# Half-width TensorE products, statistics by bn_aggr and a moved padding weight in a four-stage fused transformer kernel

## The chip, the cores and the metric

The program runs on one core of one Trainium2 chip, in one launch. The metric is the device time of one execution in microseconds. The engines are written as in the profile: PE is TensorE's matmul, PEld its weight load, DVE is VectorE, ACT is ScalarE, POOL is GpSimd, SP is SyncE.

## The reference

The input is 128 images of 3x64x64 and 128 texts of 77 tokens with 64 features. Each image gives 16 tokens, so that every batch element has T = 93 tokens of D = 64 features. Four layers with a residual follow. In short:

```python
h = concat([patches(x) @ W.T + b, txt], axis=1)           # (128, 93, 64)
h = h + window_attention(layernorm(h))                    # 8 heads of 8, windows of 64 keys
h = h + moe(layernorm(h))      # 8 experts 64->256->64, gelu, the best 2 by the gate
h = h + rwkv_mix(layernorm(h)) # k, v, r; exp(k), decay matrix, cumulative sums, quotient, Wo
h = h + mlp_moe(layernorm(h))  # shared MLP + 4 experts 64->128->64->64, the best 2
```

Attention goes over windows of 64 tokens, so the second window has 29 real tokens and 35 padded ones, whose key is the bias alone; the softmax sums over all 64.

## The kernel before, in words

The residual `k.H` lies in SBUF for the whole kernel, tokens in partitions: [93, 128 batch elements, 64]. Work goes in NG = 32 groups of GB = 4 batch elements (N = 372 token columns). Four stages run one after the other, each over all 32 groups: `embed_and_attend` (a), `mix_experts` (e), `mix_time` (t) and `mix_mlps` (m); the names of tiles and lines begin with the stage's letter. Within a stage each engine has its own instruction stream, written out by hand as a function `steps(i, p)` that works on several groups at once (for instance PE turns group i+3, multiplies for i+2 and projects i), run by the helper `pipeline` in loops unrolled by four. Engines wait for one another by semaphores alone. So the order on each engine is the order of the text, and nothing moves it.

What the change and the prediction touch:

- **Norm** (all stages). DVE takes statistics of each of the four batch elements with `bn_stats` (L209), which gives mean, count and squared deviations apart for even and odd elements. `Norm.aggregate` combines them in four small DVE instructions over the whole group: L223 and L225 (sum and difference of the halves), L229 (square), L235 (variance). POOL makes the inverse root (L247, L251), DVE centres (L260) and scales (L272), the float32 result is cut into two float16 parts (L284 or L294, L302), and PE turns these so that features lie in partitions (`Norm.turn`, L310: per batch element one float16 transpose, 93 rows to 128 columns).
- **Stage a, PE.** Order of a step: queries and keys (L619), turning of the probabilities (L639, L643), values (L560), gathering (L658, L663), scores (L572, L576), `turn`, and the projection: the bias by two float16 products 96 columns wide (L587, L589), then for each of four batch elements one float32 product for tokens 0 to 63 (L594, 64 columns wide) and one for the other 32 (L596, 32 columns wide). ACT then places the keys (L715) from L619's result; POOL masks them (L814). At the end of its step ACT copies what was gathered (L771), for which the projection waits.
- **Stage a, padding.** DVE multiplies the exponential of the one padded key by 35 (`weigh_padding`, L874) between ACT's exponential (L751) and the sum (L883).
- **Stage e, PE.** Per group 16 chunks of first-layer products (L1158: a float16 high and low weight, 128 columns wide, 372 token columns), 8 spreads of the gate's weights (L1169, 128 wide), second-layer products in 4 batches of 4 chunks (L1179: float32, two halves of 64 columns side by side), biases (L1188), `turn_outputs` (L1200: two float32 transposes, 93 wide) and the gate's own product (`Gate.multiply`, L981: 8 products 93 wide with 8 token columns moving), `Gate.turn` (L1109). Each batch of L1179 stands between two L1169.
- **Stage m, PE.** The same kinds: first layers L1571 (128 wide), second layers L1588 (two halves of 64) and L1591 (128), spreads L1600 (128), third layer L1612, L1617, L1621 (halves of 64), `turn_outputs` L1632 (93 wide) and `Gate.multiply` L981. All spreads write one PSUM bank, so that the second waits for DVE's use of the first (L1744).

In a product "128 columns wide" says how many columns of the stationary operand are loaded; that number is also the count of PSUM partitions written. The program gives each product a tile of the array: [128, 64] for widths over 32 and up to 64, [128, 32] for up to 32, [128, 128] above. A float32 product that is no transpose is two MATMUL records in the trace, a float16 product or a transpose one.

Of the kernel before, what the change touches and what calls it, by code (L numbers as in the profile page):

```python
# [8 lines left out]
ALU = mybir.AluOpType  # L9
# [6 lines left out]
D = 64  # L16
# [3 lines left out]
GB = 4  # L20
# [95 lines left out]

class Core:


    def __init__(self, nc, ctx):  # L120
# [8 lines left out]
        self.both = self.sb("means_squares", [T, 2, GB, 2])  # L129
        self.apart = self.sb("means_apart", [T, 2, GB])  # L130
        self.apart2 = self.sb("means_apart_squared", [T, 2, GB])
        self.var = self.sb("variances", [T, 2, GB])
# [21 lines left out]
    def half(self, i):  # L154

        return self.bank[i][:, :].bitcast(F16)

# [5 lines left out]
class Norm:  # L163
# [33 lines left out]
    def stats(self, dve, g, p, batches=range(GB)):  # L197
# [4 lines left out]
        if 0 in batches:  # L202

            n.two_ago(dve, lambda m: m.mv, g, lambda h: AGG * h + 2)
            if n is not self:

                dve.wait_ge(self.added, g + 1)
# [3 lines left out]
    def aggregate(self, dve, g, p, parts=range(3)):  # L211


        k, even, odd = self.k, 1, 4
        n, g = self.owner(g)
        if not n:
            return
        st = k.stats[:, p, :, :]
        if 0 in parts:
            dve.wait_ge(n.bn, GB * g + GB)  # L220

            n.two_ago(dve, lambda m: m.xc, g, lambda h: h + 1)
            self.nc.vector.tensor_tensor(k.both[:, p, :, :], st[:, :, even:even + 2], st[:, :, odd:odd + 2],  # L223
                                         ALU.add).then_inc(n.mv, 1)
            self.nc.vector.tensor_tensor(k.apart[:, p, :], st[:, :, even], st[:, :, odd],  # L225
                                         ALU.subtract).then_inc(n.mv, 1)
        if 1 in parts:
            dve.wait_ge(n.mv, AGG * g + 2)
            self.nc.vector.scalar_tensor_tensor(k.apart2[:, p, :], k.apart[:, p, :], 0.25, k.apart[:, p, :],  # L229
                                                ALU.mult, ALU.mult).then_inc(n.mv, 1)  # L230
        if 2 in parts:
            dve.wait_ge(n.mv, AGG * g + 3)

            n.two_ago(dve, lambda m: m.eps, g, lambda h: h + 1)
            self.nc.vector.scalar_tensor_tensor(k.var[:, p, :], k.both[:, p, :, 1], 1.0 / D, k.apart2[:, p, :],  # L235
                                                ALU.mult, ALU.add).then_inc(n.mv, 1)

    def root(self, pool, g, p):
# [8 lines left out]
        self.nc.gpsimd.tensor_tensor(k.vareps[:, p, :], k.var[:, p, :], k.eps[:, :], ALU.add).then_inc(n.eps, 1)  # L247
# [6 lines left out]
    def centre(self, dve, g, p):  # L254
# [4 lines left out]
        dve.wait_ge(n.mv, AGG * g + 1)  # L259
        self.nc.vector.scalar_tensor_tensor(k.xc[:, p, :, :], k.both[:, p, :, 0:1].broadcast_to([T, GB, D]), -0.5,  # L260
# [44 lines left out]
    def turn(self, pe, g, p, out):  # L305

        k = self.k
        pe.wait_ge(self.lo, g + 1)
        for b in range(GB):
            last = self.nc.tensor.transpose(out[:, b * TE:b * TE + T], k.xs[:, p, b, :], k.ch("identh")[0:T, 0:T])  # L310
        last.then_inc(self.tr, 1)
# [177 lines left out]
def embed_and_attend(k, *inputs):  # L489
# [8 lines left out]
    with ExitStack() as ctx:  # L498
# [17 lines left out]
        ot = k.sb("a_ot", [128, 2, 384])  # L516
        S0, SW, TA, TB_, O, QK, XV = 0, 2, 3, 4, 5, 6, 7
# [8 lines left out]
        SETS = 6  # L526
# [25 lines left out]
        def _(pe):  # L552
# [11 lines left out]
            def scores(g, p):  # L564
# [3 lines left out]
                for q in range(2):  # L568
# [3 lines left out]
                    nc.tensor.matmul(bank[S0 + q][:, :], qd[:, p, q, 0:2 * WIN],  # L572
                                     km[:, p, q, :, 0:WIN], start=True, stop=True).then_inc(s_s, 1)
# [7 lines left out]
            def project(g, p):  # L581
                if not exists(g):
# [4 lines left out]
                nc.tensor.matmul(bank[TB_][0:TP, 0:GB * D], k.ch("onesh"), k.hi["pb"][:, :].unsqueeze(1).broadcast_to([128, GB, D]),  # L587
                                 start=True, stop=False)
# [1305 lines left out]
```

## Time and profile before

| what | value |
|---|---|
| time, median of 3 runs | 1213.39 us (1213.17 to 5447.44) |
| profiled execution, own time | 1213.65 us |
| its span, first to last instruction | 1211.8 us |
| mean granted clock of TensorE | 0.971 |
| PE busy, share of the span | 1069.9 us, 88% |
| DVE busy | 997.0 us, 82% |
| ACT busy | 757.9 us, 63% |
| POOL busy | 535.0 us, 44% |

The three runs hold one of 5447.44 us; the median is not touched by it. Busy time is an average over four stages whose limits differ, so it is read stage by stage.

### The profile page before, as it was taken

How to read it: one execution, taken by the hardware profiler on the slowest of the kernel's cores; microseconds unless marked ns; L12 is line 12 of the kernel's file. 1: busy time of each engine (PE TensorE's matmuls, PEld its weight loads, DVE VectorE, ACT ScalarE, POOL GpSimd, SP SyncE). 2: the span in 40 equal slices, each digit the busy share in tenths (PEclk: the TensorE clock that was granted, in tenths of full speed). 3: DMA queues.
4: the chain of work that ended last, by engine and by line, in shares of the span. 5: the costliest groups of instructions: out<-in, count | busy, mean ns of one | idle time of the engine just before them, and what ended most of it. 6: DMA issues, size and time to landing. Idle time of an engine off the chain costs nothing. (4 is left out here: it accounts for less than half of the span.)

```text
span 1211.8 us, 34237 instructions
## 1 busy us (share of the span) xinstructions
PE 1069.9 (88%) x9474; PEld 672.7 (56%) x9474; DVE 997.0 (82%) x3522; ACT 757.9 (63%) x1971; POOL 535.0 (44%) x975
## 2 busy tenths in 40 slices
PE   2788888888877999999999999997777779999997
PEld 1355444444444666666666666666566635455553
DVE  1888999999996887878878788877999968888884
ACT  1476777777773666666666666664444447777774
POOL 1766777777762222222222222214555524444442
PEclk9699999999997999999999999998999979999999
DMA  5600000000000000000000000000000000000000
GB/s 187 227 6 6 1 0 0 0 0 0 1 2 1 2 2 2 0 1 1 1 1 1 1 1 1 2 2 1 1 0 0 1 1 16 15 13 16 13 15 18
DMA packets 6750, 16.87 MB, mean 14 GB/s; under 512 B 2630, under 2 KB 5606, under 8 KB 5862
## 3 DMA queue, kind: packets, MB, share of 16 engines
q1 hardware_dynamic: 6080, 15.69, 3.9%
q8 instruction: 33, 0.54, 0.2%
q14 instruction: 61, 0.50, 0.1%
q10 hardware_dynamic: 576, 0.13, 0.0%
HBM read 12.25 MB, written 3.05 MB: 13 GB/s over the span
## 5 line engine op out<-in xcount | busy, mean ns | idle before, releaser
L1291 DVE TENSOR_TENSOR e_weighed<-e_hidden,bank 128x372 f32<-128x372 f32 x512 | 272.9, 534 | 53.0 <-PE bank L1169 24.5
L1242 ACT ACTIVATE e_hidden<-bank,consts 128x372 f32<-128x372 f32 x512 | 256.8, 573 | 82.2 <-PE bank L1158 82.1
L1179 PE MATMUL bank<-e_weighed,consts 128*64 128x186 f32 x2048 | 191.2, 328 | 0.7
L302 POOL TENSOR_TENSOR norm_parts<-normed,norm_parts 93x256 f16<-93x256 f32 x128 | 87.3, 682 | 187.4 <-DVE norm_parts L284 184.6
L1158 PE MATMUL bank<-e_xt,w_hi 128*128 128x372 f16 x512 | 163.0, 323 | 0.0
L1158 PE MATMUL bank<-e_xt,w_lo 128*128 128x372 f16 x512 | 162.8, 322 | 0.0
L1179 PEld LDWEIGHTS bank<-e_weighed,consts 128*64 128x64 f32 x2048 | 134.9, 136 | 43.4 <-issue 16.9
L251 POOL TENSOR_TENSOR rstd<-var_eps,neghalf 93x4 f32<-93x4 f32 x128 | 129.3, 1010 | 10.0
L247 POOL TENSOR_TENSOR var_eps<-variances,eps 93x4 f32<-93x4 f32 x128 | 28.4, 222 | 227.4 <-DVE variances L235 226.9
L814 POOL TENSOR_TENSOR a_kmask<-a_k,consts 128x752 f32<-128x752 f32 x64 | 91.4, 1449 | 53.7 <-ACT a_k L715 53.7
L209 DVE BATCH_NORM_STATS2 stats<-residual 93x6 f32 (+1 forms) x512 | 84.1, 211 | 20.2 <-DMA residual<-tokens 19.8
L823 POOL TENSOR_TENSOR a_e<-a_e,a_rsum 128x512 f32<-128x512 f32 (+1 forms) x96 | 89.9, 951 | 11.2 <-DVE a_rsum L891 11.2
L572 PE MATMUL bank<-a_kmask,a_q 128*128 128x512 f32 x128 | 67.0, 647 | 25.0 <-ACT a_q L726 22.8
L1169 PE MATMUL bank<-e_wt,consts 128*128 128x372 f16 x256 | 83.6, 328 | 3.0 <-DVE e_weighed L1291 3.0
L1682 ACT ACTIVATE m_h<-bank,consts 128x372 f32<-128x372 f32 x96 | 54.9, 571 | 36.0 <-PE bank L1588 18.5
L272 DVE TENSOR_TENSOR normed<-centred,rstd 93x256 f32<-93x256 f32 x128 | 63.9, 499 | 13.1 <-POOL rstd L251 9.8
L1158 PEld LDWEIGHTS bank<-e_xt,w_lo 128*128 128x128 f16 x512 | 50.4, 98 | 29.1 <-issue 0.6
L1158 PEld LDWEIGHTS bank<-e_xt,w_hi 128*128 128x128 f16 x512 | 50.3, 98 | 23.6 <-issue 0.5
L294 ACT ACTIVATE norm_parts<-normed 93x256 f16<-93x256 f32 x96 | 39.7, 413 | 36.8 <-DVE normed L272 36.6
L1736 DVE TENSOR_SCALAR m_h<-bank,consts 128x372 f32<-128x372 f32 x64 | 38.7, 605 | 28.4 <-PE bank L1571 27.2
L223 DVE TENSOR_TENSOR means_squares<-stats 93x8 f32<-93x8 f32 x128 | 59.4, 464 | 1.8
L1502 DVE RECIPROCAL t_inv<-t_den 93x256 f32<-93x256 f32 x32 | 56.0, 1749 | 0.1
(217 smaller groups left out, 2690.1 us busy)
## 6 DMA issues: line engine op xcount, KB each, us to landing
pixels<-in_x SPq DMA_DIRECT2D x4, 1536.0 KB, 8.6
out<-residual SPq DMA_DIRECT2D x32, 93.0 KB
residual<-in_txt SPq DMA_DIRECT2D x2, 1232.0 KB
consts<-in_f SPq DMA_DIRECT2D x1, 2446.5 KB, 23.2
consts<-in_f SPq DMA_DIRECT2D x1, 500.5 KB, 3.9
residual<-tokens SPq DMA_DIRECT2D x12, 32.0 KB, 2.1
consts<-in_f SPq DMA_DIRECT2D x1, 376.0 KB, 14.8
residual<-tokens ACTq DMA_DIRECT2D x4, 32.0 KB, 3.2
```

The lines of the kernel that those rows point to most:

```text
L209: self.nc.vector.bn_stats(k.stats[:, p, b, :], k.H[:, rows(g, b), :]).then_inc(n.bn, 1)
L251: self.nc.gpsimd.tensor_tensor(k.rstd[:, p, :], k.vareps[:, p, :], k.neghalf[:, :], ALU.pow).then_inc(n.rstd, 1)
L272: self.nc.vector.tensor_tensor(k.xn[:, p, :, :], k.xc[:, p, :, :], k.rstd[:, p, :].unsqueeze(2).broadcast_to([T, GB, D]), ALU.mult).then_i ...
L302: self.nc.gpsimd.tensor_tensor(k.xs[:, p, :, D:2 * D], k.xn[:, p, :, :], k.xs[:, p, :, 0:D], ALU.subtract).then_inc(n.lo, 1)
L572: nc.tensor.matmul(bank[S0 + q][:, :], qd[:, p, q, 0:2 * WIN], km[:, p, q, :, 0:WIN], start=True, stop=True).then_inc(s_s, 1)
L814: nc.gpsimd.tensor_tensor(km[:, p, q, :, :], ks[:, p, q, :].unsqueeze(1).broadcast_to([128, HEADS, T + 1]), k.c("hmask").unsqueeze(2).broa ...
L823: nc.gpsimd.tensor_tensor(e, e, rs[:, p, part, :].unsqueeze(2).broadcast_to([128, HEADS, w]), ALU.mult).then_inc(s_p, 1)
L1158: last = nc.tensor.matmul(bank[HB + c % 4][:, 0:N], w[:, c * 128:(c + 1) * 128], xt[:, r, :], start=m == 0, stop=m == 1)
L1169: nc.tensor.matmul(bank[WB + e % 2][:, 0:N], sel[:, e, :], gate.wt[:, p, :], start=True, stop=True).then_inc(s_wb, 1)
L1179: last = nc.tensor.matmul(bank[YB][s * D:(s + 1) * D, 0:N // 2], w2[:, c, :], wh[:, c % RING, s * (N // 2):(s + 1) * (N // 2)], start=c == ...
L1242: nc.scalar.activation(hid[:, c % RING, :], bank[HB + c % 4][:, 0:N], ACT.Gelu, bias=b1[:, c:c + 1], scale=1.0 / WS0).then_inc(s_g, 1)
L1291: nc.vector.tensor_tensor(wh[:, c % RING, :], hid[:, c % RING, :], bank[WB + c // 2 % 2][:, 0:N], ALU.mult).then_inc(s_z, 1)
```

## The change

It has five parts.

1. Products that were 93, 96 or 128 columns wide in stages a, e and m are cut in two: columns 0 to 63, and the rest. A product of 128 becomes two of 64 (L1158, L1169, L1571, L1591, L1600, L572, and the turns L310 and L1109 in stages a, e and m, which become plain products that write float32). A product of 93 becomes one of 64 and one of 29 (L981, L1200, L1632). The projection's bias of 96 becomes 64 and 32 (L587, L589), and its eight float32 products stay 64 and 32, written by one loop. Stage t keeps its widths, as do L639, L643, L560 and L658.
2. `bn_aggr`, one instruction for each batch element, takes the place of L223 to L235; the waits stand ahead of it (`aggregate_after`). Centring waits for all four.
3. The padded keys are counted in a spare column of `a_e1`: ACT writes exp(score/scale + log 34) there with one more small activation ahead of its exponential, DVE's `weigh_padding` goes, and the sum takes one column more.
4. In stage t DVE takes `bn_stats` one group earlier and at the end of its step, and the aggregation at its head.
5. The output of gathering lies as 4 x 96 columns instead of 2 x 128 + 2 x 64.

```diff
+def halves(m=128):
+    return slice(0, D), slice(D, m)
...
+    def aggregate(self, g, p):
...
+        for b in range(GB):
+            self.nc.vector.bn_aggr(k.meanvar[:, p, b, :], k.stats[:, p, b, :]).then_inc(n.mv, 1)
...
+    def turn_by_halves(self, pe, g, p, out):
...
+        for b in range(GB):
+            for s in halves():
+                last = self.nc.tensor.matmul(out[s, b * T:(b + 1) * T], k.xs[:, p, b, s], k.ch("identh")[0:T, 0:T],
+                                             start=True, stop=True)
...
-                nc.tensor.matmul(bank[TB_][0:TP, 0:GB * D], k.ch("onesh"), k.hi["pb"][:, :].unsqueeze(1).broadcast_to([128, GB, D]),
-                                 start=True, stop=False)
...
+                for m, w in enumerate((k.hi["pb"], k.lo["pb"])):
+                    for t in halves(TP):
+                        nc.tensor.matmul(bank[TB_][t, 0:GB * D], k.ch("onesh")[:, t],
+                                         w[:, :].unsqueeze(1).broadcast_to([128, GB, D]), start=m == 0, stop=m == 1)
...
+                    for t in halves(TP):
+                        last = nc.tensor.matmul(bank[TB_][t, b * D:(b + 1) * D], ot[:, p, b * TP:(b + 1) * TP][:, t],
...
+                if part == 2:
+                    nc.scalar.activation(e1[:, p, :, W1K], e1[:, p, :, W1Q], ACT.Exp, bias=others[:, :],
+                                         scale=SCALE).then_inc(s_pad, 1)
+                    act.wait_ge(s_pad, g + 1)
...
-                last = self.nc.tensor.matmul(out[0:T, b * self.E:(b + 1) * self.E], xt[:, b * T:(b + 1) * T],
-                                             w[:, 0:self.E], start=m == 0, stop=m == 1)
+                for s in halves(T):
+                    last = self.nc.tensor.matmul(out[s, b * self.E:(b + 1) * self.E], xt[:, b * T:(b + 1) * T][:, s],
+                                                 w[:, 0:self.E], start=m == 0, stop=m == 1)
...
-                    last = nc.tensor.matmul(bank[HB + c % 4][:, 0:N], w[:, c * 128:(c + 1) * 128], xt[:, r, :],
-                                            start=m == 0, stop=m == 1)
+                    for s in range(2):
+                        last = nc.tensor.matmul(bank[HB + c % 4][s * D:(s + 1) * D, 0:N],
+                                                w[:, c * 128 + s * D:c * 128 + (s + 1) * D], xt[:, r, :],
+                                                start=m == 0, stop=m == 1)
...
-                    last = nc.tensor.transpose(bank[XB][0:T, b * 128:(b + 1) * 128], yt[:, p, b * T:(b + 1) * T], k.c("ident"))
+                    for t in halves(T):
+                        last = nc.tensor.matmul(bank[XB][t, b * 128:(b + 1) * 128], yt[:, p, b * T:(b + 1) * T][:, t],
+                                                k.c("ident"), start=True, stop=True)
```

PE in stage a, from the gathering to the projection of one group, before (`a_ot` is what was gathered, `pb` the projection's bias; 96x256 is 96 columns wide with 256 moving):

```order
L658 MATMUL bank<-a_p0t,a_v 32x128 x8
L663 MATMUL bank<-a_p1t,a_v 64x64 x4
L572 MATMUL bank<-a_kmask,a_q 128x512 x2
L576 MATMUL bank<-a_kmask,a_q 64x240 x2
L310 MATMUL bank<-consts,norm_parts 128x93 x4
L587 MATMUL bank<-pb_hi,consts 96x256
L589 MATMUL bank<-pb_lo,consts 96x256
L594 MATMUL bank<-consts,a_ot 64x64
L596 MATMUL bank<-consts,a_ot 32x64
```

The same stretch in the changed kernel (its line numbers are its own):

```order
L673 MATMUL bank<-a_p1t,a_v 64x2x32 x4
L582 MATMUL bank<-a_kmask,a_q 64x512 x4
L587 MATMUL bank<-a_kmask,a_q 64x240 x2
L317 MATMUL bank<-consts,norm_parts 64x93 x8
L600 MATMUL bank<-pb_hi,consts 64x256
L600 MATMUL bank<-pb_hi,consts 32x256
L600 MATMUL bank<-pb_lo,consts 64x256
L600 MATMUL bank<-pb_lo,consts 32x256
L605 MATMUL bank<-consts,a_ot 64x64
L605 MATMUL bank<-consts,a_ot 32x64
```

The scores and the turn are now 64 wide like their neighbours; the projection is twelve products that go 64, 32, 64, 32 from its first to its last, where it was two of 96 and then eight in that pattern.

PE in stage e, the end of a batch of first-layer products, the outputs' turn (`e_yt`) and a batch of the second layer, before:

```order
L1158 MATMUL bank<-e_xt,w_hi 128x372
L1158 MATMUL bank<-e_xt,w_lo 128x372
L1200 MATMUL bank<-consts,e_yt 93x128 x2
L1169 MATMUL bank<-e_wt,consts 128x372
L1179 MATMUL bank<-e_weighed,consts 64x186 x8
L1169 MATMUL bank<-e_wt,consts 128x372
```

and in the changed kernel:

```order
L1168 MATMUL bank<-e_xt,w_hi 64x372 x2
L1168 MATMUL bank<-e_xt,w_lo 64x372 x2
L1215 MATMUL bank<-consts,e_yt 64x128
L1215 MATMUL bank<-consts,e_yt 29x128
L1215 MATMUL bank<-consts,e_yt 64x128
L1215 MATMUL bank<-consts,e_yt 29x128
L1181 MATMUL bank<-e_wt,consts 64x372 x2
L1193 MATMUL bank<-e_weighed,consts 64x186 x8
L1181 MATMUL bank<-e_wt,consts 64x372 x2
```

All of it is now 64 wide but the outputs' turn, which goes 64, 29, 64, 29. The gate's product goes the same way, sixteen products where there were eight; its first rows on PE in stage e, in the changed kernel:

```order
L317 MATMUL bank<-consts,norm_parts 64x93 x8
L988 MATMUL bank<-g0w_hi,e_xt 64x8
L988 MATMUL bank<-g0w_hi,e_xt 29x8
L988 MATMUL bank<-g0w_lo,e_xt 64x8
L988 MATMUL bank<-g0w_lo,e_xt 29x8
```

No product moved past another; only widths and counts did. On DVE in stage t `bn_stats` moved behind the quotient and `bn_aggr` to the head of the step.

## Rows read from the trace of the kernel before

**Rows 1.** One line's instructions, the residual's addition: stages a, e and m.

```profile
L898 DVE TENSOR_TENSOR residual<-residual,bank x32: 401/417/419, 60.2 to 373.4; 93x256 f32 x24, 93x256 f32<-93x256 f32 x8
...
L1310 DVE TENSOR_TENSOR residual<-residual,bank x32: 400/407/417, 402.7 to 820.4; 93x256 f32 x24, 93x256 f32<-93x256 f32 x8
...
L1778 DVE TENSOR_TENSOR residual<-residual,bank x32: 404/406/416, 1000.0 to 1208.1; 93x256 f32 x24, 93x256 f32<-93x256 f32 x8
```

**Rows 2.** Busy time by stretch (us), PE, PEld, DVE, ACT, POOL, clock: stages e, t, m.

```profile
450.00:700.00 250.00, 246.45 (x2296) 166.19 (x2294) 202.29 (x729) 164.43 (x365) 59.15 (x162) 1.00 0.00 1
840.00:975.00 135.00, 99.17 (x853) 81.44 (x851) 130.61 (x427) 61.72 (x258) 74.47 (x115) 0.98 0.00 0
...
1020.00:1190.00 170.00, 166.02 (x1392) 86.52 (x1391) 139.26 (x736) 126.64 (x297) 79.23 (x225) 1.00 0.05 14
```

**Rows 3.** Timeline of PE in stage e: start us, length us, operation.

```profile
503.05 0.32 PE L1158 MATMUL bank<-e_xt,w_lo 128*128 128x372 f16 x1
503.21 0.17 PE L981 MATMUL bank<-g0w_hi,e_xt 128*93 128x8 f16 x1
...
503.55 0.32 PE L1169 MATMUL bank<-e_wt,consts 128*128 128x372 f16 x1
503.80 1.48 PE L1179 MATMUL bank<-e_weighed,consts 128*64 128x186 f32 x16
505.21 0.33 PE L1169 MATMUL bank<-e_wt,consts 128*128 128x372 f16 x1
```

**Rows 4.** Timeline of PE in stage e, biases and outputs' turn.

```profile
508.37 0.25 PE L1188 MATMUL bank<-e_wt,b_hi 128*64 128x186 f16 x2
508.45 0.25 PE L1188 MATMUL bank<-e_wt,b_lo 128*64 128x186 f16 x2
508.63 0.33 PE L1169 MATMUL bank<-e_wt,consts 128*128 128x372 f16 x1
...
510.06 0.38 PE L1200 MATMUL bank<-consts,e_yt 128*93 128x128 f32 x2
510.28 0.32 PE L1169 MATMUL bank<-e_wt,consts 128*128 128x372 f16 x1
```

**Rows 5.** Timeline of PE in stage a, gathering and projection.

```profile
250.18 0.45 PE L663 MATMUL bank<-a_p1t,a_v 128*64 128x64 f32 x8 [0.37 <-ACT a_p1t L762]
...
254.46 0.31 PE L587 MATMUL bank<-pb_hi,consts 128*96 128x256 f16 x1 [0.26 <-ACT a_ot L771]
...
254.81 0.33 PE L594 MATMUL bank<-consts,a_ot 128*64 128x64 f32 x2
255.07 0.30 PE L596 MATMUL bank<-consts,a_ot 128*32 128x64 f32 x2
255.30 0.33 PE L594 MATMUL bank<-consts,a_ot 128*64 128x64 f32 x2
...
256.76 0.28 PE L619 MATMUL bank<-a_xt,qkvw_hi 128*64 128x186 f16 x2
```

**Rows 6.** Timeline of ACT in stage a, one step.

```profile
257.40 0.42 ACT L715 ACTIVATE a_k<-bank,consts 128x186 f32<-128x186 f32 x1 [2.63 <-PE bank L619]
...
262.41 0.94 ACT L744 ACTIVATE a_v<-bank 29x64 f32<-29x64 f32 x4
...
263.80 0.58 ACT L771 ACTIVATE a_ot<-bank,consts 128x384 f32<-128x384 f32 x1
```

**Rows 7.** Timeline of PE in stage m, the two spreads.

```profile
1094.45 0.33 PE L1600 MATMUL bank<-m_wt,consts 128*128 128x372 f16 x1 [0.23 <-ACT m_wt L1114]
1094.71 0.85 PE L1588 MATMUL bank<-m_h,consts 128*64 128x372 f32 x4
1095.51 0.33 PE L1600 MATMUL bank<-m_wt,consts 128*128 128x372 f16 x1
```

**Rows 8.** Groups of DVE instructions in stage t: count, busy us, mean ns.

```profile
L209 DVE BATCH_NORM_STATS2 stats<-residual 93x6 f32 (+1 forms) x104 | 15.5, 210 | 0.0
...
L223 DVE TENSOR_TENSOR means_squares<-stats 93x8 f32<-93x8 f32 x26 | 4.2, 163 | 1.3
```

More of the change, by code:

```diff
@@ L525, in embed_and_attend @@
         VE = 6
-        SETS = 6
+        SETS = 7
         hq, lq = k.hi["qkvw"], k.lo["qkvw"]
@@ L605, in columns @@
                 wait(pe, s_ve, VE * (g - 1))
-                n.turn(pe, g, p, k.half(XV))
+                n.turn_by_halves(pe, g, p, bank[XV])
             def queries_keys(g, p):
@@ L1108, in turn @@
         for b in range(GB):
-            last = self.nc.tensor.transpose(out[:, b * TE:b * TE + T], self.parts[:, b, :], self.k.ch("identh")[0:T, 0:T])
+            for s in halves():
+                last = self.nc.tensor.matmul(out[s, b * T:(b + 1) * T], self.parts[:, b, s], self.k.ch("identh")[0:T, 0:T],
+                                             start=True, stop=True)
         last.then_inc(self.s_tr, 1)
@@ L1168, in spread @@
                 wait(pe, s_z, CH * g + 2 * e - 2)
-                nc.tensor.matmul(bank[WB + e % 2][:, 0:N], sel[:, e, :], gate.wt[:, p, :], start=True, stop=True).then_inc(s_wb, 1)
+                for s in range(2):
+                    last = nc.tensor.matmul(bank[WB + e % 2][s * D:(s + 1) * D, 0:N], sel[:, e, s * D:(s + 1) * D],
+                                            gate.wt[:, p, :], start=True, stop=True)
+                last.then_inc(s_wb, 1)
             def second(g, p, c):
@@ L1599, in spread @@
                 wait(pe, s_z, 2 * g + j)
-                nc.tensor.matmul(bank[WB][:, 0:N], sel[:, j, :], gate.wt[:, p, :], start=True, stop=True).then_inc(s_wb, 1)
+                for s in range(2):
+                    last = nc.tensor.matmul(bank[WB][s * D:(s + 1) * D, 0:N], sel[:, j, s * D:(s + 1) * D],
+                                            gate.wt[:, p, :], start=True, stop=True)
+                last.then_inc(s_wb, 1)
             def third(g, p):
@@ L1631, in turn_outputs @@
                 for b in range(2):
-                    last = nc.tensor.transpose(bank[TB_][0:T, b * 128:(b + 1) * 128], yt[:, p, b * T:(b + 1) * T], k.c("ident"))
+                    for t in halves(T):
+                        last = nc.tensor.matmul(bank[TB_][t, b * 128:(b + 1) * 128], yt[:, p, b * T:(b + 1) * T][:, t],
+                                                k.c("ident"), start=True, stop=True)
                 last.then_inc(s_ytr, 1)
@@ L1704, in steps @@
                     wait(act, gate.s_log, i)
-                    nc.scalar.activation(columns_of(xt[:, q, :]), k.turned(XB), ACT.Copy).then_inc(s_xt, 1)
+                    nc.scalar.activation(columns_of(xt[:, q, :]), k.columns(XB), ACT.Copy).then_inc(s_xt, 1)
                 first(i, p, 4)
```

137 lines of the change are left out of this document (60 added, 77 removed).

## The prediction
> **What bounds the kernel now.** I read four views, in this order. First the line of each stage's residual addition, which comes once per group and so shows the length of a stage: 32 additions from 60.2 to 373.4 us in stage a, from 402.7 to 820.4 in e, from 1000.0 to 1208.1 in m [rows 1]. That is 10.1, 13.5 and 6.7 us a group, the last ones of a stage being shorter. Then the busy time by stretch: in e PE is busy 246.5 of 250 us and DVE 202.3, in m PE 166.0 of 170 and DVE 139.3, but in t DVE is busy 130.6 of 135 and PE 99.2 [rows 2]. So PE sets stages e and m, DVE sets t. The granted clock is 1.00 there, 0.98 in t, the upper of the two levels.
>
> Third, PE's timeline, read from start to start, since the lengths overlap. In stage e a product of 372 columns takes 0.16 us (503.05 to 503.21). But from a spread L1169 to the 64-wide batch L1179 behind it 0.25 us pass (503.55 to 503.80), and the batch of 16 records takes 1.41 us to the next spread (503.80 to 505.21) [rows 3]. The eight products of 186 columns in it run two by two: the biases show two float16 halves of 186 columns every 0.08 us (508.37 to 508.45), the time of one alone [rows 4]. A float32 product streams four times as long per column, so a pair takes 0.315 and four pairs 1.26. One batch thus pays 0.09 going in and 0.15 coming out and starting. The biases pay 0.10 on their way out too (508.45 to 508.63, where 0.08 would do) [rows 4]. So PE stands empty some 0.1 us whenever the width changes between 128 and 64, and the first product behind that shows its weight load as well.
>
> Fourth, stage a, where no engine is full. ACT works without a break from L715 at 257.40 to L771's end at 264.38, and L715 had stood 2.63 us waiting for PE's L619 [rows 6]. PE waits for L771 (0.26 us), projects from 254.46 to 256.76, and only then does L619, from whose start 0.64 us pass to the next L715 at 257.40 [rows 5, 6]. So ACT's 7.0 us and PE's 3.0 us make one loop of 10 us. DVE and POOL lie beside it.
>
> **What decides it: 64 beside 32.** The change makes nearly all products 64 wide, but what was 93 or 96 becomes 64 and 29 or 32, in turn. The trace of before holds just this pattern: L594 and L596, float32, 64 and 32 wide, in different columns of the array, no semaphore between them. They start 0.26 and 0.23 us apart (254.81, 255.07, 255.30) [rows 5]. Streaming 64 columns in float32 takes 0.108 (by the 0.315 of 186 columns). So each alternation costs 0.15 behind a load of 64 and 0.12 behind one of 32, and the two do not run together. Beside it L663, four float32 products of 64 columns all 64 wide, takes 0.45 us with its tail [rows 5]. Different positions alone don't cost; different widths do. TensorEngine Tiling (Array Packing), a page of the Trainium skill, says under Key Properties that changing the tiling mode, not just the tile, drains TensorE, and lists 128x64 and 128x32 as two configurations: by that rule each alternation drains, and these rows agree with it.
>
> **The change part by part.** Times are per group.
>
> Stage e. *Round trips gone:* four batches of L1179, each 0.09 + 0.15 + 0.01 = 0.255, together -1.02 us. The paired L1158 (32) and L1169 (8) cost what they did, by the pairs of the biases; the turns, 8 halves for 4, too. *Gate's product:* 8 products took 0.34 us (503.21 to 503.55) [rows 3]; now 16 in the pattern 64, 29. Such a short float16 product switching width is not in the trace. Its nearest rows are 0.04 each as they are now, and 0.26 each as L594. I take the drain of 0.10 (biases to L1169 [rows 4], float16) and 0.01 to 0.03 for an exposed load, half that of float32: 0.12 each, 1.9 in all, +1.55 us. *Outputs' turn:* two transposes took 0.22 (510.06 to 510.28) [rows 4]; now four float32 products of 128 columns, streaming 0.217 each, with 0.15 and 0.12 in turn: 1.4 less the first load, 1.37, +1.15 us. Sum +1.68; 31 groups: +52 us. DVE, 48 us idle in those 250, has room to hide the aggregation and the longer waits.
>
> Stage m. The same +1.55 and +1.15. Of its three round trips two go, -0.53. The third gives nothing: the second spread starts 1.06 us after the first (1094.45, 1095.51) [rows 7], for it waits for DVE's product of 0.54 us on the first, which itself waits some 0.45 for the spread. What PE saves inside, it waits. Sum +2.17, 31 groups: +67 us.
>
> Stage a. *Projection:* the bias took 0.35 (254.46 to 254.81) [rows 5]; now four products of 256 columns, 0.107 each in streaming plus 0.12: 0.90, +0.55 us. The eight float32 products go on as they were. *Padding:* ACT gets one small activation inside its unbroken chain and waits for its own result; L744, of like size, takes 0.94 for 4 [rows 6]: +0.24. Both lie on the loop. The scores and the turn lose two switches, but PE waits for L771 behind them, so that is worth nothing here; neither is the multiplication that DVE loses, nor the four small operations, since DVE is beside the loop. Sum +0.79, 31 groups: +24 us.
>
> Stage t. PE and ACT do what they did. DVE loses four small operations (L223: 0.16 each) and gets four bn_aggr, which no row shows; L209, on 64 columns, takes 0.15 [rows 8]. So bn_aggr lies between nothing and 0.16 a piece, and the gain between 0.6 and 0 us a group. But PE and ACT pass work to and fro beside DVE, and I take the value near L223, hardly a gain: -2 us in all, with ends of -15 and +3. The `bn_stats` moved ahead of the addition delays it by 0.5 us; the next that waits for the addition is PE's output of the following group, a step later.
>
> Sum: 52 + 67 + 24 - 2 = +141 us on the profiled execution's 1213.65, 1.85 of it outside the span: 1355 us. The median of the runs, 1213.39, is 0.3 below that execution, which changes nothing.
>
> **The rivals.** *64 and 32 run side by side after all.* Then everything is one mode. The projection falls from 2.30 to about 0.75 us (0.24 for the bias, four pairs at 0.12), the loop of a by 1.31 with the added activation; e gains 1.02 less 0.21 for the turn by plain products; m gains 0.53 less 0.21. That is 41 + 25 + 10 + 2 = 78 us: 1136 us. It speaks for it that halves at different positions do overlap; against it stands the pair L594 and L596, whose positions are the same as the new ones. The two sides meet where an alternation costs about 0.04 us; the rows say 0.12. [...]
>
> *A short alternation costs other than 0.12.* Over 32 groups in two stages there are 1024 of them. At the present 0.04 each it is 77 us less: 1278. If each took its full length of 0.17 to 0.19 us [rows 3], 65 more: 1420.
>
> *Pairs of 372 columns don't overlap* under two loads of 64. Then each of the 40 wide products in e costs 0.157 more, 201 us in all, and m 80 more: about 1635. The float16 pairs of 186 columns speak against it [rows 4].
>
> **How the numbers follow.** The forecast gets 0.75; side by side 0.07; cheap short alternations 0.08; dear ones 0.07; no overlap 0.03. The range of 8 in 10 goes from 1285 to 1415: 1355 with the price of a short alternation between 0.05 and 0.17, and some error in what of it the waits give back. About 2% is what a measurement tells from no change. Faster by that only the first rival: 0.07. Within 2%: 0.02, for a mixture of it with the forecast. Slower: 0.91.
>
> **What would show it.** In the changed profile PE would start L988's 16 products 0.11 to 0.13 us apart, 1.9 us in all, L1215 some 0.35 apart, and L600 0.22 apart. The first spread and the batch behind it would be 0.16 apart instead of 0.25, the batch 1.26. Stage e would be near 15.1 us a group, m near 9, a near 10.8, t unchanged at 4.5. The prediction is wrong at its root if the starts of 64 and 29 lie some 0.01 us apart in pairs; and its stage a is wrong if ACT no longer works unbroken from keys to L771's successor, which would mean that the loop runs elsewhere.

## The result, and the profile after

The changed kernel took 1414.47 us in the median of four runs (1412.18 to 1417.6), the kernel before 1214.67 beside it: a ratio of 1.165 (95% interval 1.161 to 1.169). The forecast was 1355 in a range of 1285 to 1415. The direction came as forecast, and so did what a steady group costs in stages e and m. The size did not: 200 us more instead of 141. The median lies at the range's upper end, and the profiled execution, for which the sum was made, took 1416.14 us, just above it.

The line of the residual's addition in the changed kernel, stages a, e, t and m (duration ns min/median/max, first and last start us), beside [rows 1]:

```profile
L906 DVE TENSOR_TENSOR residual<-residual,bank x32: 416/417/418, 57.9 to 415.9; 93x256 f32 x24, 93x256 f32<-93x256 f32 x8
L1328 DVE TENSOR_TENSOR residual<-residual,bank x32: 404/407/416, 448.6 to 935.9; 93x256 f32 x24, 93x256 f32<-93x256 f32 x8
L1528 DVE TENSOR_TENSOR residual<-residual,bank x32: 409/417/418, 952.2 to 1102.2; 93x256 f32 x24, 93x256 f32<-93x256 f32 x8
L1799 DVE TENSOR_TENSOR residual<-residual,bank x32: 416/418/419, 1128.5 to 1410.6; 93x256 f32 x24, 93x256 f32<-93x256 f32 x8
```

In stage t of the kernel before it is:

```profile
L1513 DVE TENSOR_TENSOR residual<-residual,bank x32: 408/411/417, 837.5 to 977.9; 93x256 f32 x24, 93x256 f32<-93x256 f32 x8
```

From first to last addition, and against the forecast:

| stage | before | after | more | forecast |
|---|---|---|---|---|
| a | 313.2 | 358.0 | +44.8 | +24 |
| e | 417.7 | 487.3 | +69.6 | +52 |
| t | 140.4 | 150.0 | +9.6 | -2 |
| m | 208.1 | 282.1 | +74.0 | +67 |
| ahead, between, behind | | | +4.5 | 0 |
| span | 1211.8 | 1414.3 | +202.5 | +141 |

PE's timeline in the changed kernel: the gate's product in stage e (L988), the projection in stage a (L600, L605) and the outputs' turn in stage e (L1215). In these three each row holds products of 64 and of 29 or 32 in turn:

```profile
614.39 0.32 PE L1168 MATMUL bank<-e_xt,w_lo 128*64 128x372 f16 x2
614.55 0.28 PE L988 MATMUL bank<-g0w_hi,e_xt 128*64 128x8 f16 x2
614.76 0.30 PE L988 MATMUL bank<-g0w_lo,e_xt 128*64 128x8 f16 x2
...
616.39 0.35 PE L1181 MATMUL bank<-e_wt,consts 128*64 128x372 f16 x2
616.57 0.33 PE L1193 MATMUL bank<-e_weighed,consts 128*64 128x186 f32 x2
...
176.16 0.51 PE L600 MATMUL bank<-pb_hi,consts 128*64 128x256 f16 x2 [0.88 <-ACT a_ot L785]
176.60 0.51 PE L600 MATMUL bank<-pb_lo,consts 128*64 128x256 f16 x2
177.04 2.02 PE L605 MATMUL bank<-consts,a_ot 128*64 128x64 f32 x16
178.99 0.28 PE L628 MATMUL bank<-a_xt,qkvw_hi 128*64 128x186 f16 x2
...
622.42 1.41 PE L1215 MATMUL bank<-consts,e_yt 128*64 128x128 f32 x8
623.76 0.35 PE L1181 MATMUL bank<-e_wt,consts 128*64 128x372 f16 x2
```

The gate's sixteen products take 1.84 us (614.55 to 616.39), as against 0.34 [rows 3]; L600 takes 0.88 (176.16 to 177.04), as against 0.35 [rows 5]; the outputs' turn takes 1.34 (622.42 to 623.76), as against 0.22 [rows 4]; and two 372-column products side by side still take 0.16 (614.39 to 614.55).

What the forecast did not have stands in the same timeline, at the jump of PE's loop in stage e, and in the busy time by stretch (PE, PEld, DVE, ACT, POOL, then the granted clock):

```profile
520.25 0.32 PE L1181 MATMUL bank<-e_wt,consts 128*64 128x372 f16 x2
524.20 0.51 PE L1168 MATMUL bank<-e_xt,w_hi 128*64 128x372 f16 x2 [3.63 <-issue]
524.48 0.53 PE L1168 MATMUL bank<-e_xt,w_lo 128*64 128x372 f16 x2
```
```profile
505.00:515.00 10.00, 10.00 (x125) 7.43 (x119) 7.10 (x27) 6.63 (x15) 3.55 (x9) 1.00 0.01 2
524.00:527.60 3.60, 3.40 (x20) 1.98 (x20) 1.20 (x4) 2.26 (x5) 0.43 (x1) 0.53 0.03 7
```

PE stands for 3.63 us and waits for nothing that the profile shows. Then pairs that took 0.16 us take 0.31: the granted clock, 1.00 before, is 0.53 from 524.0 to 527.6, which is the lower of its two levels for nearly all of it. This happens at each of the five jumps: twenty-four groups of stage e lie about 15.1 us apart, as forecast, and five 20 to 21 us. In stage a the steady groups are 10.85 us apart, and about every third is 12.2 to 12.3, with a fall of the clock in it. Four groups of stage m have one too (10.65 to 10.84 us instead of 8.98).

### The profile page after: what moved, and what is told of

Read it like the earlier page. It is cut to its first block and busy times, and to the rows that moved or that the text cites. A ratio compares the mean times of both kernels' runs of the same rounds, so it can differ in the third digit from the quotient of the medians.

```text
span 1414.3 us, 41109 instructions
## 1 busy us (share of the span) xinstructions
PE 1240.3 (88%) x12930; PEld 853.3 (60%) x12930; DVE 938.8 (66%) x3490; ACT 761.6 (54%) x2003; POOL 548.4 (39%) x976
## 5 line engine op out<-in xcount | busy, mean ns | idle before, releaser
L1168 PE MATMUL bank<-e_xt,w_hi 128*64 128x372 f16 x1024 | 167.2, 330 | 17.1 <-issue 17.1
L1168 PE MATMUL bank<-e_xt,w_lo 128*64 128x372 f16 x1024 | 167.3, 330 | 0.0
L891 DVE TENSOR_REDUCE a_sum<-a_e 128x8 f32<-128x512 f32 (+1 forms) x96 | 55.5, 579 | 51.5 <-ACT a_e L765 51.5
L582 PE MATMUL bank<-a_kmask,a_q 128*64 128x512 f32 x256 | 64.9, 627 | 24.4 <-ACT a_q L736 22.2
L1181 PE MATMUL bank<-e_wt,consts 128*64 128x372 f16 x512 | 84.9, 330 | 0.0
L1168 PEld LDWEIGHTS bank<-e_xt,w_hi 128*64 128x64 f16 x1024 | 59.2, 112 | 40.2 <-issue 18.6
L1608 PE MATMUL bank<-m_h,consts 128*64 128x372 f32 x384 | 79.6, 493 | 0.1
L1168 PEld LDWEIGHTS bank<-e_xt,w_lo 128*64 128x64 f16 x1024 | 59.3, 113 | 22.8
L258 DVE SCALAR_TENSOR_TENSOR centred<-means_variances,residual 93x256 f32<-93x256 f32 x128 | 69.4, 542 | 3.0
L605 PE MATMUL bank<-consts,a_ot 128*64 128x64 f32 (+1 forms) x512 | 69.0, 250 | 0.0
```

The lines of the kernel that those rows point to most:

```text
L258: self.nc.vector.scalar_tensor_tensor(k.xc[:, p, :, :], k.meanvar[:, p, :, 0:1].broadcast_to([T, GB, D]), -1.0, k.H[:, group(g), :], ALU.m ...
L1168: last = nc.tensor.matmul(bank[HB + c % 4][s * D:(s + 1) * D, 0:N], w[:, c * 128 + s * D:c * 128 + (s + 1) * D], xt[:, r, :], start=m == 0 ...
L1181: last = nc.tensor.matmul(bank[WB + e % 2][s * D:(s + 1) * D, 0:N], sel[:, e, s * D:(s + 1) * D], gate.wt[:, p, :], start=True, stop=True)
L1608: last = nc.tensor.matmul(at[s * D:(s + 1) * D, 0:N], w, h, start=True, stop=True)
```

## The experiments

Each kernel ran beside the kernel before; a ratio compares the two. Stage lengths are first to last addition, in the profiled execution.

### Same pieces, sorted by width, and equal widths

`sorted_widths`, in the gate, and likewise in the outputs' turn and the projection:

```diff
-        for b in range(GB):
-            for m, w in enumerate(self.w):
-                for s in halves(T):
+        for s in halves(T):
+            for b in range(GB):
+                for m, w in enumerate(self.w):
```

> The changed kernel with the same products, as many and as wide, in another order: in the gate's product, the outputs' turn and the projection all pieces of 64 come first and then all of 29 or 32, so that the width changes twice in such a block and not at every product. Theory 1 (the change of the width is what costs): gate 0.25 to 0.6 us instead of 1.84, outputs 0.4 to 0.8 instead of 1.37, projection with its bias 0.9 to 1.6 instead of 2.83; stage e 12.6 to 13.2 us per group, m 6.5 to 7.2, a 8.8 to 9.8, no falls of the clock inside a; 1165 to 1200 us. Rival (each narrow product is dear by itself, or two products side by side need equal widths and the single ones cost full time): the gate stays over 1 us, 1300 to 1415 us.

`pad64`:

```diff
 def halves(m=128):
-    return slice(0, D), slice(D, m)
+    return slice(0, D), slice(D, 2 * D)
...
-                    last = self.nc.tensor.matmul(out[s, b * self.E:(b + 1) * self.E], xt[:, b * T:(b + 1) * T][:, s],
+                    last = self.nc.tensor.matmul(out[s, b * self.E:(b + 1) * self.E], xt[:, b * T:b * T + 128][:, s],
```

and likewise for `yt`, `ot` and the bias; the three buffers are some columns longer, and the rest of them is zero.

> The changed kernel with the pieces of 29 and 32 columns made 64 wide in the gate's product, the outputs' turn and the projection (bias and products): the rows that are written in addition are not read. As many products as in the changed kernel, none under 64 wide in stage e and m. Theory 1 (the price is the alternation of 64 with 29 or 32): the sixteen gate products take 0.4 to 0.7 us instead of 1.84, the turn of the outputs 0.4 to 0.6 instead of 1.37; stage e 12.5 to 13.0 us per group instead of 15.07, m 6.6 to 7.1 instead of 8.98, a 9.8 to 10.5 instead of 10.85; 1230 to 1265 us with the loop turns of e still 4.5 to 6 us long. Rival (the price is that of sixteen products with 8 moving columns each, or of products that are cut in two at all): gate 1.8 us, outputs 1.3 us, 1400 to 1420 us.

Measured: 1262.36 us sorted (ratio 1.041, 1.038 to 1.044), 1162.99 us padded (0.959, 0.956 to 0.961). PE's timeline of `pad64`, gate and projection, then that of `sorted_widths`, projection:

```profile
445.39 0.17 PE L990 MATMUL bank<-g0w_hi,e_xt 128*64 128x8 f16 x1
445.41 0.17 PE L990 MATMUL bank<-g0w_lo,e_xt 128*64 128x8 f16 x1
...
445.45 0.20 PE L990 MATMUL bank<-g0w_hi,e_xt 128*64 128x8 f16 x2
445.48 0.20 PE L990 MATMUL bank<-g0w_lo,e_xt 128*64 128x8 f16 x2
...
184.27 0.30 PE L601 MATMUL bank<-pb_hi,consts 128*64 128x256 f16 x2 [0.85 <-ACT a_ot L786]
184.40 0.28 PE L601 MATMUL bank<-pb_lo,consts 128*64 128x256 f16 x2
184.51 0.63 PE L606 MATMUL bank<-consts,a_ot 128*64 128x64 f32 x16
184.98 0.25 PE L629 MATMUL bank<-a_xt,qkvw_hi 128*64 128x186 f16 x2
```
```profile
190.34 1.25 PE L605 MATMUL bank<-consts,a_ot 128*64 128x64 f32 x16
191.51 0.28 PE L628 MATMUL bank<-a_xt,qkvw_hi 128*64 128x186 f16 x2
```

The projection's eight products take 1.95 us in turn (177.04 to 178.99), 1.17 sorted, 0.47 padded. So two prices are in it. The change of width is one, and sorting takes it away: 152 us of the whole kernel, some 20 of them in falls of the clock in stages a and m that go with it. The other is that 64 and 29 or 32 do not run together, while 64 and 64 do: the padded pairs of the gate start 0.03 us apart. With the two changes of width that sorting leaves, this is another 99 us. Padding computes more and costs nothing. The forecast of the sorted kernel, 1165 to 1200, missed by 62 us, since it left the second price out; the rival is half right. The padded one came out at 1163, 67 us under its 1230 to 1265. Stage a fell to 8.7 us a group where 9.8 to 10.5 was expected, which is 35 us, and m to 6.46 under 6.6; the rest was an error of adding up, since the low ends of the expectation's own stages, with stage t and the 130 us outside the stages, come to about 1200 us.

### Whole products again

`undo_narrow`, and likewise for the outputs' turn and the bias:

```diff
-                for s in halves(T):
-                    last = self.nc.tensor.matmul(out[s, b * self.E:(b + 1) * self.E], xt[:, b * T:(b + 1) * T][:, s],
-                                                 w[:, 0:self.E], start=m == 0, stop=m == 1)
+                last = self.nc.tensor.matmul(out[0:T, b * self.E:(b + 1) * self.E], xt[:, b * T:(b + 1) * T],
+                                             w[:, 0:self.E], start=m == 0, stop=m == 1)
```

> The changed kernel with the gate's product, the outputs' turn (93 columns) and the projection's bias (96) in one piece again; the 128-wide products stay cut in two 64s, and the projection's eight products stay 64 beside 32 as in the kernel before. Theory 1: stage e loses 1.5 (gate) and 0.9 to 1.1 (outputs) of its 15.07 and pays two changes between wide and 64 at each, 12.6 to 13.0 us per group; m 6.6 to 7.0; a 10.1 to 10.6, with few or no falls of the clock; loop turns of e still near 5 us; 1195 to 1225 us. Rival (the 64-wide pairs themselves carry a part of the loss): over 1240 us.

`all_whole`, besides these, and likewise for all that had been 128 wide:

```diff
-                    for s in range(2):
-                        last = nc.tensor.matmul(bank[HB + c % 4][s * D:(s + 1) * D, 0:N],
-                                                w[:, c * 128 + s * D:c * 128 + (s + 1) * D], xt[:, r, :],
-                                                start=m == 0, stop=m == 1)
+                    last = nc.tensor.matmul(bank[HB + c % 4][:, 0:N], w[:, c * 128:(c + 1) * 128], xt[:, r, :],
+                                            start=m == 0, stop=m == 1)
```

> The changed kernel with every product of TensorE in stages a, e and m in one piece again (128, 96 or 93 columns wide); bn_aggr, the padding column, stage t's order and the 4 x 96 columns stay. Theory 1 (the widths carry the loss, through the alternation of 64 and 29 or 32 columns, through a longer loop body in e and through falls of the granted clock): the time of before, 1205 to 1225 us, stage e 13.4 us per group with loop turns of about 1.1 us, no falls of the granted clock inside stage a, about 10 us per group there. Theory 2 (bn_aggr, the padding column and the order carry a part): stage a keeps groups of 12.3 us and falls of the clock, stage t keeps 4.75 with 5.9 at each loop turn, 1230 to 1250 us. For stage t alone, whose products the change left as they were, both say 4.75 and 5.9, about 10 us in all.

`before_proj64`, the kernel before with only this, and a bias 128 wide:

```diff
-                    last = nc.tensor.matmul(y[WIN:TP], ot[:, p, 256 + q * 64 + s * 32:][:, 0:32],
+                    last = nc.tensor.matmul(y[WIN:128], ot[:, p, 256 + q * 64 + s * 32:][:, 0:64],
```

> The kernel before with one edit: the four 32-wide products of the projection in stage a are 64 wide (the rows written in addition are not read), and its bias 128 wide instead of 96. Theory (the alternation of 64 and 32 that the kernel before already had costs what it cost in the changed kernel): the eight products take 0.5 to 0.65 us instead of 1.95, stage a 8.4 to 8.9 us per group instead of 9.97, 1168 to 1184 us. Rival (ScalarE or VectorE sets stage a's step, and TensorE only waits longer): a 9.6 to 10 us per group, 1200 to 1215 us.

Measured: 1217.92 us (1.006), 1237.21 (1.020) and 1178.49 (0.972, 0.970 to 0.974). `undo_narrow`: groups of 12.92 in e, 6.86 in m, 10.31 in a; `all_whole`: 13.42, 6.86 and 10.31. The 128 to 64 cuts alone so gain 0.50 us a group in e, nothing in m or a. `all_whole` holds what the widths don't explain, 24 us, taken apart below. Its total is what its Theory 2 said, but stage a has groups of 10.31 and falls of the clock only at its start and end, where that theory had 12.3. `before_proj64` shows that the kernel before already paid this price in L594 and L596: the eight products take 0.51 us, and stage a is 279.3 us long instead of 313.2.

### The jump of PE's loop

`e_straight` and `before_unroll8` on PE's stage e:

```diff
-            pipeline(pe, steps, -2, 2, NG - 6, ring=4)
+            for i in range(-2, NG + 1):
+                steps(i, i % 4)
```
```diff
-            pipeline(pe, steps, -2, 2, NG - 6, ring=4)
+            with pe.Fori(0, 3) as turn:
+                i = pe.snap(turn * 8 + 2)
+                for j in range(8):
+                    steps(i + j, (2 + j) % 4)
...
```

> The changed kernel with TensorE's instructions of stage e written out for all 32 groups, with no loop; the products are the same, in the same order. Theory 1 (a loop body that no longer stays where it was fetched makes TensorE wait at each jump back): the five groups of 20 to 21 us in stage e become 15.07, no fall of the granted clock there, 27 us less, 1382 to 1392 us. Rival (it is the rate at which instructions are fetched that is short, or ScalarE's or VectorE's loop turn): the same 27 us stay as waits, or grow, 1410 us or more.

> The kernel before with TensorE's loop of stage e over eight groups instead of four, nothing else: 3 turns with 2 jumps back instead of 5. Theory 1 (the length of the body decides): fetches of instructions all through stage e, and at each of the two jumps a wait of over 3 us, so that the two groups there take 18 to 19.5 us instead of 13.42, where before has 5 turns that cost 1.1 us each; 1214 to 1220 us. Rival (the jump costs what it costs, whatever the body's length): two groups with 15.2 and 12.7 us, 1208 to 1212 us.

Measured: 1390.69 us (1.148), 24 less than the changed kernel, and 1216.97 (1.003, 1.001 to 1.005). Stage e is 20.4 us shorter in `e_straight`; the rest lies in stages that the edit does not touch, mostly in fewer falls of the clock. PE's waits in stage e: of the changed kernel, of `e_straight`, of the kernel before, of `before_unroll8` (us in total, times, longest):

```profile
PE bank L1168 <- issue: 17.1, 5, 3.6
```
```profile
PE bank L1193 <- DVE e_weighed L1308: 3.0, 5, 0.7
```
```profile
PE bank L1169 <- DVE e_weighed L1291: 3.0, 5, 0.6
```
```profile
PE bank L1158 <- issue: 3.9, 2, 2.2
```

The wait for "issue" goes with the jump, and comes with a longer body. What is left at a turn (2 us in one group, less 0.6 in the next, where the expectation had nothing) is a wait for DVE, which has its own jump. A queue of instruction packets, q8, tells why; that it is PE's follows from its count, which changes with edits of PE's text alone. Packets, MB and share from 460 to 740 us in the changed kernel, in `e_straight` and in `before_unroll8`, and over the whole span in the kernel before:

```profile
q8 instruction: 38, 0.62, 1.0%
```
```profile
q8 instruction: 27, 0.44, 0.6%
```
```profile
q8 instruction: 24, 0.39, 0.6%
```
```profile
q8 instruction: 33, 0.54, 0.2%
```

The kernel before fetches nothing for PE in that stretch: its 33 packets lie elsewhere. Its loop body of four groups has 504 products' records (126 a group), each with a weight load, and is not fetched again from turn to turn. Nor is that of `undo_narrow`, 696 records (one packet from 470 to 740 us), whose turns took 15.4 to 15.9 us where an excess of 5 was expected. The 752 of the changed kernel are fetched again, those of `pad64` and `sorted_widths` too (43 packets in 280 us each), and so are the 1008 of eight groups before. So in these kernels the limit lies between 696 and 752 records with their loads. Straight code is fetched as well, 27 packets in `e_straight`, but PE does not wait for it; the wait came only where a jump and a fetch met. The Trainium skill's Runtime: NRT & Kernel Launch, Instruction fetch mechanics, says that fetching is sequential, in blocks of 16 KiB, and that a taken branch to a block no longer held stalls. The packets are of that size and the trace agrees. By the page's 2048 instructions for PE the changed body would fit (an estimate: 752 records and as many loads are 1504, waits and register instructions not counted); the measurement decides. In `before_unroll8` PE stood 1.7 and 2.2 us at the two jumps, not the over 3 that I expected; why they cost less there than the 3.3 to 3.6 us of the changed kernel stays open.

### bn_aggr, the padding column and the order

`before_pad_order`, in the kernel before, besides the padding column of the change:

```diff
-                n.stats(dve, i + 4, p)
                 n.aggregate(dve, i + 4, p, (0,))
...
+                n.stats(dve, i + 5, q)
                 if exists(i):
                     dve.wait_ge(s_out, i + 1)
```

> The kernel before with two parts of the change alone: in stage a the padding column (ScalarE's small activation in place of VectorE's multiplication), in stage t the statistics one group earlier and at the end of the step; the four small instructions of the aggregation stay, no width changes. It splits the 24 us that the changed kernel with whole widths is over the one before (stage a +13, e +4, t +10). Theory A (bn_aggr is the cost in t, the padding column in a): a 10.2 to 10.4 us per group, t 4.5 to 4.6, 1222 to 1230 us. Theory B (the order is the cost in t): t 4.75, 5.9 at the loop turns, a 10.2 to 10.4, 1230 to 1238 us. Theory C (bn_aggr is the cost in both): a 9.97, t 4.53, 1210 to 1218 us.

`after_padback`, in the changed kernel:

```diff
-                if part == 2:
-                    nc.scalar.activation(e1[:, p, :, W1K], e1[:, p, :, W1Q], ACT.Exp, bias=others[:, :],
-                                         scale=SCALE).then_inc(s_pad, 1)
-                    act.wait_ge(s_pad, g + 1)
...
+                weigh_padding(i + 1, q)
```

> The changed kernel with VectorE's multiplication for the padded keys again instead of ScalarE's small activation and the spare column; every width stays. In the changed kernel's stage a a group takes 10.85 us, and in some of them 12.2 to 12.3, where the granted clock falls to half; the kernel with the projection's bias in one piece and the one with the widths sorted have the same waits of TensorE for ScalarE (0.9 us at the projection) and no such falls. Theory (the run of alternating 64 and 32 in the projection brings the falls): steady groups of 10.5, the falls stay, about as many; stage a 345 to 352 us, 1400 to 1408 us. Rival (it is TensorE's wait at the projection, which the padding column made longer): the wait shrinks to 0.5 to 0.6 us, the falls go, stage a 325 to 335 us, 1380 to 1392 us.

Measured: 1240.27 us (1.024) and 1392.47 (1.150), 22 less than the changed kernel. Stage a is 326.3 us long in `before_pad_order` and 326.4 in `all_whole`: all 13 us there are the padding column's, 0.34 a group and the rest in two early groups where the clock fell. Stage t takes 139.5 us with the new order and 150.0 with bn_aggr besides. So stages a and t came out as Theory A has them; the total missed its 1222 to 1230 by 10 us, through stage e (below). But it isn't the operation bn_aggr that costs. DVE in stage t of `all_whole`, then of `before_pad_order`:

```profile
918.87 0.59 DVE L214 BATCH_NORM_STATS2 stats<-residual 93x6 f32 x4
919.61 0.42 DVE L1525 TENSOR_TENSOR residual<-residual,bank 93x256 f32 x1 [0.15 <-DVE stats L214]
919.95 0.37 DVE L234 BATCH_NORM_AGGREGATE means_variances<-stats 93x2 f32<-93x6 f32 x4
920.35 0.42 DVE L258 SCALAR_TENSOR_TENSOR centred<-means_variances,residual 93x256 f32<-93x256 f32 x1
```
```profile
919.15 0.59 DVE L209 BATCH_NORM_STATS2 stats<-residual 93x6 f32 x4
919.66 0.40 DVE L1518 TENSOR_TENSOR residual<-residual,bank 93x256 f32 x1
919.99 0.19 DVE L223 TENSOR_TENSOR means_squares<-stats 93x8 f32<-93x8 f32 x1
920.10 0.15 DVE L225 TENSOR_TENSOR means_apart<-stats 93x4 f32<-93x4 f32 x1
```

Four bn_aggr take 0.40 us, start to start, and the four small instructions 0.11 each, as much. What costs is the wait of `aggregate_after`, which stands ahead of the addition: from statistics to addition 0.74 us instead of 0.51. DVE sets stage t, and its steady group takes 4.75 us instead of 4.53. That is read from the two timelines; no run moved the wait alone. How much it makes in the whole stage shows in `pad64`, which has the same text in stage t:

```profile
L1532 DVE TENSOR_TENSOR residual<-residual,bank x32: 410/417/418, 793.0 to 937.7; 93x256 f32 x24, 93x256 f32<-93x256 f32 x8
```

Its 144.7 us are 5.2 more than 139.5. The other 5.3 us of `all_whole`, and of the changed kernel, are four loop turns of 5.9 us, where `pad64` has 4.75: the granted clock falls there (0.84 from 888.5 to 899.2 us in `all_whole`, 1.00 in the same groups of `pad64`). What decides whether it falls stays open.

The 4 us of stage e in `all_whole` lie at its five loop turns, 15.9 to 16.1 us instead of 15.2. DVE waits for its own statistics in that stage, 2.8 us in 11 places, which it does not in the kernel before; whether that is the cause was not tried.

Stage e of `before_pad_order`, which no edit touches, grew by 15.7 us. At its five jumps DVE stands a second time:

```profile
DVE normed L272 <- issue: 7.4, 5, 1.6
```

That wait isn't there in the kernel before, and the granted clock falls behind all five. Why stays open: DVE's text in stage e is the same, and only what it does ahead of it is shorter.

In the middle of stage a the falls came only where two things met; in its first and last groups other kernels have some too. PE's waits for the gathered copy, and the granted clock, both from 200 to 330 us: the changed kernel, `undo_narrow`, `after_padback`:

```profile
PE bank L600 <- ACT a_ot L785: 9.8, 11, 0.9
...
200.00:330.00 130.00, 107.85 (x1058) 65.07 (x1057) 89.18 (x268) 83.71 (x239) 85.70 (x91) 0.95 0.00 0
```
```profile
PE bank L599 <- ACT a_ot L784: 10.7, 12, 0.9
...
200.00:330.00 130.00, 104.81 (x1118) 62.29 (x1120) 96.78 (x294) 92.20 (x264) 94.80 (x101) 1.00 0.00 0
```
```profile
PE bank L600 <- ACT a_ot L781: 6.4, 12, 0.6
...
200.00:330.00 130.00, 109.66 (x1134) 64.45 (x1133) 99.65 (x302) 86.89 (x248) 93.50 (x98) 1.00 0.00 0
```

With the wait of 0.9 us and no bias in pieces the clock stays up; with the pieces and a wait of 0.6 it stays up too. Only where both met did it fall, to 0.95 on average. So my theory in `after_padback`, the alternation alone, falls. Its rival, the wait, gave the numbers (stage a 332.3 us), but the wait alone does not do it either, as `undo_narrow` shows. The padding column costs 11 us of steady time there (0.37 in 31 groups) and about 14 through the clock. It isn't the number of pieces: `sorted_widths` has the same twelve and the wait of 0.9 us, and its clock is 1.00 in that stretch. But its projection takes 1.83 us in all and the changed kernel's 2.83, so whether the alternation itself or the longer time does it stays open.

### Towards a faster kernel

`pad64_straight` is `pad64` with the loop of `e_straight`.

> The kernel with 64-wide second pieces, and TensorE's stage e written out for all 32 groups. Theory (a jump back over a body that has to be fetched anew costs 4 to 5 us each of five times, whatever the widths): the five groups of about 18 us become 14 or less, stage e 391 to 396 us instead of 415, in all 1137 to 1147 us. Rival (straight code is fetched no faster than 12.55 us per group use it up, as it was at 15.07): waits at every fetch, no gain or a loss, 1160 us or more.

`best_pe` is `pad64_straight` with the four small instructions and `weigh_padding` of before. `best_pe_dve` also has:

```diff
-            pipeline(dve, steps, -3, 2, NG - 6)
+            for i in range(-3, NG + 1):
+                steps(i, i % 2)
```

> The kernel with 64-wide second pieces and TensorE's stage e written out, and besides without bn_aggr (the four small instructions again) and without the padding column (VectorE's multiplication again); stage t's order stays. Theory (each part costs what it cost alone): stage a 0.3 us less per group than 8.68, stage t 139 to 141 us instead of 145, 1125 to 1137 us. Rival (at the shorter step another engine sets the time, VectorE in stage a above all, so that the padding column no longer costs and its going brings nothing or a loss): 1141 us or more.

> The same, and VectorE's stage e written out for all groups too. Theory (what is left at a loop turn of stage e, 2.2 us net beside 12.55, is VectorE's own jump, 2.8 us without work at each of five): the five groups of 15.3 us become 12.6, 8 to 12 us less than the kernel with TensorE's alone. Rival (ScalarE's loop takes its place, or straight code of VectorE is fetched too slowly): less than 3 us.

Measured: 1146.03 us (0.946, 0.943 to 0.949), 1137.83 (0.939, 0.937 to 0.941) and 1130.49 (0.932, 0.930 to 0.935). The last beats the kernel before by 6.7%, the changed one by 20%. The additions of `best_pe_dve`, stages a, e, t, m:

```profile
L920 DVE TENSOR_TENSOR residual<-residual,bank x32: 400/402/418, 57.8 to 334.9; 93x256 f32 x24, 93x256 f32<-93x256 f32 x8
L1345 DVE TENSOR_TENSOR residual<-residual,bank x32: 405/407/419, 363.6 to 749.6; 93x256 f32<-93x256 f32 x32
L1549 DVE TENSOR_TENSOR residual<-residual,bank x32: 395/399/417, 765.7 to 905.3; 93x256 f32 x24, 93x256 f32<-93x256 f32 x8
L1823 DVE TENSOR_TENSOR residual<-residual,bank x32: 403/404/417, 927.0 to 1125.1; 93x256 f32 x24, 93x256 f32<-93x256 f32 x8
```

`pad64_straight` came in its range, but its stage e is 398.9 us long, not 391 to 396: the loop turns took 15.2 to 15.6 us, since DVE's jump was left. In `best_pe` stage t gave its 6 us. Stage a lost 2.6 by the padding's return: 277.1 us as against 274.5 in `pad64_straight`. At this shorter step the column's 0.34 us are no longer on the path, as its rival has it. Stage e gave 5.2 us that the expectation did not have, at its loop turns, as in `all_whole`; even so the total missed its range by a microsecond. DVE's jump was worth 7.7 us in stage e (393.7 to 386.0), just under the 8 expected.

## Why the prediction came out as it did

- **64 beside 32 is dear: right.** Forecast for the gate 1.9 us in all, measured 1.84; for the outputs' turn 1.37, measured 1.34; for the bias 0.90, measured 0.88. `sorted_widths` shows the alternation to be the cause: the gate's same sixteen products take 0.61 us there. The Trainium skill's TensorEngine Tiling (Array Packing), Key Properties, has it that a change of mode drains, and the trace agrees.
- **Round trips gone, pairs side by side: right.** Spread to batch 0.18 us instead of 0.25 behind the gate and 0.16 elsewhere, the batch 1.26; a stage of 64s throughout (`pad64`) takes 12.55 us a group in e instead of 13.42. That is 0.87 less, where the first rival had 0.81.
- **The sums per group: right in e and m.** 15.07 against 15.1, 8.98 against 9. Stage a steady 10.85 against 10.8, which was 9.97 + 0.79 = 10.76 rounded: the difference is the padding, put at 0.24 where it costs 0.34 to 0.37.
- **The failed step is the sum over groups**, "31 groups" times the change of a steady one. It took the loop turns and the granted clock as they were in the kernel before and so added nothing for them, and they are most of the 61 us by which the span outgrew the forecast. In e the longer loop body made PE wait at five jumps, 20 us with the falls behind them (stage e 487.3 to 466.9 in `e_straight`). In a falls of the clock cost about 14, the underpriced padding column 3 to 4. In m four falls cost 7; `sorted_widths`, `undo_narrow` and `pad64` have none there, so they go with the alternating widths.
- **Stage t: wrong sign.** -2 was forecast, +9.6 measured. bn_aggr itself came out as assumed, hardly a gain. But the edit was priced by its operations; the wait that moved ahead of the addition was seen as a delay for others only, not as idle time of the engine that sets the stage. The longer steady group makes 4.3 of the 9.6 us (140.4 to 144.7 in `pad64`), falls of the clock at four loop turns the other 5.3.
- **The rivals.** Side by side would have been 1136. That is about what equal widths give once the jumps go (1146: stage a 38.7 us shorter than before, e 18.8, m 9.9, where the rival had 41, 25 and 10), so its arithmetic was good and its premise false. Products of equal width in different columns do run together here, 64 beside 29 or 32 in no run. Pairs of 372 columns do overlap, and short alternations cost 0.115, not 0.04 or 0.18.

## What to carry to other kernels

Cut or pad products so that neighbours load the same width class: a piece of 29 made 64 wide is free beside its partner, while a narrow one in turn with it costs a change each time. Price an edit that lengthens a loop body, or moves a wait, also at the jump and on the engine that sets the stage; the steady step does not show it. Look in the profile for waits on "issue" that recur once a turn, and for instruction packets through a loop that had none.

## What the runs showed of the hardware that I had not expected

- At each jump of its loop in stage e PE stood 3.3 to 3.6 us with 752 records in the body, and 0.6 us (for DVE) with 504. DVE's own five jumps cost 7.7 us in stage e of `best_pe`, and none in `best_pe_dve`, where it has no loop there.
- In stage a the upper clock was kept from 200 to 330 us with waits of 0.9 us and a projection of 1.8 or 2.3 us, and with waits of 0.6 us and one of 2.83 us, and lost in part (0.95) with waits of 0.9 us and 2.83 us.
- A float16 product of 8 moving columns costs 0.115 us when the width changes ahead of it, and 0.016 beside an equal partner (16 in 0.25 us).
- A wait for DVE's own statistics ahead of an instruction that does not need them made the step to it 0.74 us instead of 0.51.
